# A Hyena block with a mixture of experts: step 3's second forward half behind batch 1's inverse, and the last two expert units in token halves

### What is the reference?

```python
h = layernorm(x) * (1 + ca) + sa
res = depthwise_conv3((h @ w_in.T + b_in).transpose(0, 2, 1))
x_n, v = res.reshape(B, ORDER + 1, D, L)[:, :-1], res.reshape(B, ORDER + 1, D, L)[:, -1]
for n in range(ORDER):
    y = irfft(rfft(v, 2 * L) * rfft(filt[n], 2 * L))[..., :L]
    v = y * x_n[:, n]
x = x + ga * (v.transpose(0, 2, 1) @ w_out.T + b_out)
h = layernorm(x) * (1 + cb) + sb
scores = sigmoid(h @ gate_weight.T)
combine = top6_of_best_4_groups(scores + correction)      # weights scaled to 2.5
moe = sum(combine[:, e] * ((silu(h @ g_e.T) * (h @ u_e.T)) @ d_e.T) for e in range(32))
x = x + gb * (moe + (silu(h @ g_s.T) * (h @ u_s.T)) @ d_s.T)
```

### What was edited?

In step 3, TensorE's second forward half goes behind batch 0's inverse, batch 0's output projection and batch 1's inverse, and the 24 filling products that stood behind the projection are gone. ScalarE splits the spectra of (3, 0) before it copies the odd part of the second half, and VectorE folds the second half behind batch 0's norm and batch 1's gate. The loops over the last two batches on four engines are written out. The last two expert units go in halves of 256 tokens, with sums in banks 0 and 1, their own turn, addition and store; unit 16's first half is split by VectorE and its second by GpSimd.

```diff
...
         def before(u):
 
             return u - USLOTS if u >= USLOTS else max(r for r in range(NU) if r % USLOTS == u % USLOTS) - NU
+
+        LAST_UNIT = (B - 1, PAIRS)
+        HALVES = (slice(0, LH), slice(LH, L))
 
         def half_slot(u):
             return HSLOTS - 1 if u == PAIRS else u % (HSLOTS - 1)
...
             sp.wait_ge(comb_kept, 16 * B)
             with sp.Fori(2, B) as b:
                 spread_weights(b, False)
-            store(B)
-            sp.wait_ge(stored, 16 * B)
+            for i in range(2):
+                sp.wait_ge(tail_out, i + 1)
+                sp.dma_start(out[B - 1, i * LH:(i + 1) * LH].rearrange("(j p) d -> p j d", p=P),
+                             x[:, B - 1, 2 * i:2 * i + 2]).then_inc(stored, 16)
+            sp.wait_ge(stored, 16 * (B + 1))
 
         @block.gpsimd
         def _(pool):
...
             def experts(b):
 
                 for u in range(NU):
+                    if (b, u) == LAST_UNIT:
+                        pool.wait_ge(tail_hi, 2)
+                        gp.tensor_tensor(act_lo[:, half_slot(u), HALVES[1]], act[:, u % USLOTS, HALVES[1]],
+                                         act_hi[:, half_slot(u), HALVES[1]].bitcast(F32), ALU.subtract).then_inc(tail_lo_odd, 1)
+                        return
+                    if (b, u + 1) == LAST_UNIT:
+                        pool.wait_ge(act_hi_done, unit(b, u))
+                        for cut in HALVES:
+                            gp.tensor_tensor(act_lo[:, half_slot(u), cut], act[:, u % USLOTS, cut],
+                                             act_hi[:, half_slot(u), cut].bitcast(F32), ALU.subtract).then_inc(tail_lo_first, 1)
+                        continue
                     pool.wait_ge(act_hi_done, unit(b, u))
                     gp.tensor_tensor(act_lo[:, half_slot(u)], act[:, u % USLOTS], act_hi[:, half_slot(u)].bitcast(F32),
                                             ALU.subtract).then_inc(act_lo_done, 1)
...
             for u in range(RAW):
                 weigh_raw(u)
             experts(0)
-            with pool.Fori(1, B) as b:
+            for b in range(1, B):
                 experts(b)
 
         @block.scalar
...
                 if s == 0:
                     for b in range(HB, B):
                         h_channels(b)
+                if s == STEPS - 1:
+                    spectra_and_weights(s, 0)
                 copy_odd(NK + NK * s + 1, bank[STEP_ODD[1]])
                 if s == 0:
                     for m in range(HB, B):
...
                 if s < 2:
                     for m in step_projections(s):
                         project(m)
-                if s:
+                if 0 < s < STEPS - 1:
                     spectra_and_weights(s, 0)
 
             def normalise(b, tiles=range(NJ)):
...
                 silu(0, u)
             experts(0, True)
             experts(1, False)
-            with act_e.Fori(2, B) as b:
+            for b in range(2, B):
                 experts(b, False)
-            high(B, -1)
-            moe_sum(B)
+            u = PAIRS
+            act_e.wait_ge(down_mm, unit(B - 1, half_before(u)))
+            for i, cut in enumerate(HALVES):
+                act_e.wait_ge(tail_act, i + 1)
+                sc.activation(act_hi[:, half_slot(u), cut], act[:, u % USLOTS, cut], ACT.Copy).then_inc(tail_hi, 1)
+            act_e.wait_ge(down_mm, unit(B - 1, u - 2))
+            act_e.wait_ge(moe_tr, B - 1)
+            gate_column = modT[:, GB, B - 1:B]
+            sc.activation(moe_t[:], bank[6][:], ACT.Copy, scale=gate_column).then_inc(moe_done, 1)
+            for i, cut in enumerate(HALVES):
+                act_e.wait_ge(tail_down, i + 1)
+                sc.activation(silu_shared[:, cut], bank[i][:, 0:LH], ACT.Copy, scale=gate_column).then_inc(tail_sum, 1)
 
         @block.vector
         def _(dve):
...
             multiply_spectra(LAST, 0)
             gate(LAST - 1, 0)
             add_products(LAST, 0)
-            fold_step(LAST, 1)
             residual(0)
             tile_stats(0)
             norm_scale(slice(0, NJ), norm_tables(1, NJ))
             normalise(0)
             gate(LAST - 1, 1)
+            fold_step(LAST, 1)
             multiply_spectra(LAST, 1)
             add_products(LAST, 1)
             dve.wait_ge(tables_done, 1)
...
                         dve.wait_ge(gated_done, PAIRS * b + u + 1 - RAW)
                         ve.tensor_tensor(act[:, u % USLOTS], bank[GATE_BANKS[u % USLOTS]][:], act[:, u % USLOTS],
                                          ALU.mult).then_inc(act_done, 1)
+                    elif (b, u) == LAST_UNIT:
+                        dve.wait_ge(silu_done, unit(b, u))
+                        for cut in HALVES:
+                            ve.tensor_tensor(act[:, u % USLOTS, cut], bank[UP_BANKS[u % USLOTS]][:, cut], silu_shared[:, cut],
+                                             ALU.mult).then_inc(tail_act, 1)
+                        dve.wait_ge(tail_act, 1)
+                        dve.wait_ge(tail_hi, 1)
+                        ve.tensor_tensor(act_lo[:, half_slot(u), HALVES[0]], act[:, u % USLOTS, HALVES[0]],
+                                         act_hi[:, half_slot(u), HALVES[0]].bitcast(F32), ALU.subtract).then_inc(tail_lo_even, 1)
                     else:
                         dve.wait_ge(silu_done, unit(b, u))
                         ve.tensor_tensor(act[:, u % USLOTS], bank[UP_BANKS[u % USLOTS]][:], silu_shared[:],
...
 
             experts(0, True)
             experts(1, False)
-            with dve.Fori(2, B) as b:
+            for b in range(2, B):
                 experts(b, False)
             output(B)
+            dve.wait_ge(out_done, B)
+            for i in range(2):
+                dve.wait_ge(tail_turned, i + 1)
+                done = x[:, B - 1, 2 * i:2 * i + 2].rearrange("p j d -> p (j d)")
+                ve.tensor_tensor(done, bank[2 + i][:, 0:LH], done, ALU.add).then_inc(tail_out, 1)
 
         @block.tensor
         def _(pe):
...
                     to_tokens(s)
                     for m in step_projections(s):
                         project(m)
-                step_forward(s)
+                step_forward(s, range(NK) if s < STEPS - 1 else (0,))
                 if s == 1:
                     for m in step_projections(1):
                         project(m)
                 if s == 1:
                     pe.wait_ge(inv_in, 32)
-                if s:
+                if s == STEPS - 1:
+                    back(s - 1, 0)
+                    attention_out(0)
+                    back(s - 1, 1)
+                    step_forward(s, (1,))
+                elif s:
                     for b in step_batches(s - 1):
                         back(s - 1, b)
             def batch_tokens(b):
...
                 three(bank[GATE_BANKS[u % USLOTS]][:], halves(w_hi, w_lo, slice(None), u, 0), tokens, True, True).then_inc(gate_mm, 1)
                 three(bank[UP_BANKS[u % USLOTS]][:], halves(w_hi, w_lo, slice(None), u, 1), tokens, True, True).then_inc(up_mm, 1)
 
-            attention_out(0)
-            fill(bank[6], inv_hi, 24)
             turn_norm(0, 1)
             attention_out(1)
             pe.wait_ge(late_in, 16)
...
                 if isinstance(b, int) and NU * b + d == 0:
                     pe.wait_ge(x1_done, HB + 1)
                 three(bank[6][:], halves(w_hi, w_lo, slice(None), u, 2), (act_hi[:, half_slot(u)], act_lo[:, half_slot(u)]),
-                      u == 0, u == NU - 1).then_inc(down_mm, 1)
+                      u == 0, u == NU - 1 or (b, d) == (B, -LAG)).then_inc(down_mm, 1)
 
             def turn_sum(b):
 
...
             experts(1, False)
             pe.wait_ge(comb_t_done, B)
             pe.wait_ge(h2_lo_done, B)
-            with pe.Fori(2, B) as b:
+            for b in range(2, B):
                 experts(b, False)
-            for d in range(-LAG, 0):
-                down(B, d)
-            turn_sum(B)
+            down(B, -LAG)
+            pe.wait_ge(tail_act, 2)
+            for i, cut in enumerate(HALVES):
+                u = PAIRS - 1
+                pe.wait_ge(tail_lo_first, i + 1)
+                three(bank[i][:, 0:LH], halves(w_hi, w_lo, slice(None), u, 2),
+                      (act_hi[:, half_slot(u), cut], act_lo[:, half_slot(u), cut]), True, False)
+            for i, cut in enumerate(HALVES):
+                u = PAIRS
+                pe.wait_ge((tail_lo_even, tail_lo_odd)[i], 1)
+                three(bank[i][:, 0:LH], halves(w_hi, w_lo, slice(None), u, 2),
+                      (act_hi[:, half_slot(u), cut], act_lo[:, half_slot(u), cut]), False, True).then_inc(tail_down, 1)
+                if i == 0:
+                    turn_sum(B)
+            for i in range(2):
+                pe.wait_ge(tail_sum, i + 1)
+                for j in range(2):
+                    last = te.transpose(bank[2 + i][:, j * P:(j + 1) * P], silu_shared[:, (2 * i + j) * P:(2 * i + j + 1) * P],
```

(5 more changed lines are left out.)

### What did one profiled run look like?

The page is one execution under the profiler, slowest core; times in us unless marked ns, Lnnn a source line. Parts: engine busy times, 40 slices in busy tenths (PEclk is TensorE's granted clock), DMA queues, the critical chain, the costliest instruction groups (busy, mean ns, idle before and its releaser), DMA issues.

```text
span 278.6 us, 4449 instructions
## 1 busy us (share of the span) xinstructions
PE 251.2 (90%) x1305; PEld 204.3 (73%) x1305; DVE 214.7 (77%) x497; ACT 151.5 (54%) x286; POOL 172.6 (62%) x149
## 2 busy tenths in 40 slices
PE   1798798988999997978999989999979999999993
PEld 0776785785979975967787768786758888888871
DVE  0899799899999799796799579999377665666650
ACT  2289665765457125049984655544464554655450
POOL 1335977995978937084788745554555656655661
PEclk9999999999999999999999999999999999999999
DMA  4897003112020200298341254541398543348501
GB/s 151 199 410 289 0 1 68 47 56 58 2 56 2 58 0 0 69 184 157 103 95 40 87 152 114 144 119 49 83 159 165 153 132 114 94 131 144 121 0 38
DMA packets 18066, 28.17 MB, mean 101 GB/s; under 512 B 3193, under 2 KB 7934, under 8 KB 17534
## 3 DMA queue, kind: packets, MB, share of 16 engines
q1 hardware_dynamic: 17470, 23.74, 34.5%
q0 software_dynamic: 576, 4.19, 4.0%
HBM read 26.62 MB, written 1.31 MB: 100 GB/s over the span
## 4 chain that ended last, share of the span: by engine, by line
DVE 28%; POOL 25%; issue 22%; PE 12%; ACT 8%; DMA 2%; POOLq 1%; SPq 1%; DVEq 0%
POOL act_lo L516 23%; PE bank L1123 3%; PE bank L1125 3%; PE bank L1124 3%; DVE stats L783 2%; DVE y L904 2%; DMA x<-in_x 2%; DVE bank L907 2%; DVE act L1088 2%; ACT xhat L676 1%; DVE gates L863 1%; ACT v L584 1%; POOL w_lo L466 1%; DVE act L1092 1%; DVE v L921 1%
## 5 line engine op out<-in xcount | busy, mean ns | idle before, releaser
L516 POOL TENSOR_TENSOR act_lo<-act,act_hi 128x512 fp32r<-128x512 f32 x68 | 87.9, 1295 | 56.8 <-ACT act_hi L718 56.4
L1088 DVE TENSOR_TENSOR act<-bank,pair_weights 128x512 f32<-128x512 f32 x62 | 42.8, 690 | 30.4 <-PE bank L1125 22.0
L1123 PE MATMUL bank<-tok_hi,w_lo 128*128 128x512 f32 (+1 forms) x136 | 55.3, 407 | 3.3 <-DVE y L915 1.7
L729 ACT ACTIVATE bank<-bank 128x512 f32<-128x512 f32 x62 | 36.1, 582 | 39.5 <-PE bank L1125 39.3
L718 ACT ACTIVATE act_hi<-act 128x512 fp32r<-128x512 f32 x68 | 42.5, 625 | 26.4 <-DVE act L1092 25.2
L1125 PE MATMUL bank<-tok_hi,w_hi 128*128 128x512 f32 (+1 forms) x136 | 53.6, 394 | 0.0
L1124 PE MATMUL bank<-tok_lo,w_hi 128*128 128x512 f32 (+1 forms) x136 | 53.6, 394 | 0.0
L1092 DVE TENSOR_TENSOR act<-bank,act 128x512 f32<-128x512 f32 x62 | 42.9, 692 | 5.9 <-ACT bank L729 1.9
L1123 PEld LDWEIGHTS bank<-tok_hi,w_lo 128*128 128x128 f32 x136 | 25.6, 188 | 10.1 <-DVE act L1092 2.8
L1123 PE MATMUL bank<-act_hi,w_lo 128*128 128x512 f32 x68 | 27.8, 409 | 4.0 <-ACT moe_t L723 2.5
L1125 PEld LDWEIGHTS bank<-tok_hi,w_hi 128*128 128x128 f32 x136 | 25.6, 188 | 6.1
(11 more groups left out here) (171 smaller groups left out, 518.7 us busy)
## 6 DMA issues: line engine op xcount, KB each, us to landing
pair_weights<-comb_rows SPq DMA_DIRECT2D x128, 128.0 KB, 3.2
w_stage<-in_w_experts SPq DMA_DIRECT2D x8, 384.0 KB, 3.2
x<-in_x SPq DMA_DIRECT2D x4, 256.0 KB, 5.8
fwd_hi<-in_fwd_hi POOLq DMA_DIRECT2D x1, 1024.0 KB, 5.3
fwd_lo<-in_fwd_lo POOLq DMA_DIRECT2D x1, 1024.0 KB, 7.9
inv_hi<-in_inv_hi POOLq DMA_DIRECT2D x1, 1024.0 KB, 9.8
inv_lo<-in_inv_lo POOLq DMA_DIRECT2D x1, 1024.0 KB, 12.2
out<-x SPq DMA_DIRECT2D x4, 256.0 KB, 2.5
```

The costliest lines, as they stand in the source:

```text
L516: gp.tensor_tensor(act_lo[:, half_slot(u)], act[:, u % USLOTS], act_hi[:, half_slot(u)].bitcast(F32), ALU.subtract).then_inc(act_lo_done, 1)
L729: sc.activation(gate[:] if u < PAIRS else silu_shared[:], gate[:], ACT.Silu).then_inc(silu_done, 1)
L1088: ve.tensor_tensor(act[:, u % USLOTS], bank[UP_BANKS[u % USLOTS]][:], pair_weights[:, u % WSLOTS], ALU.mult).then_inc(gated_done, 1)
L1123: te.matmul(dst, sl, mh, start=start, stop=False)
```

### What were the times without the change?

| quantity | before |
| --- | --- |
| median of 3 runs | 278.72 us (277.25 to 278.85) |
| the profiled execution's own time | 280.42 us |
| its span in the trace | 278.6 us |
| TensorE busy | 251.2 us (90%) |
| VectorE busy | 214.7 us (77%) |
| GpSimd busy | 172.6 us (62%) |
| ScalarE busy | 151.5 us (54%) |
| granted TensorE clock, all 40 slices | 9 tenths or more |

### Did it help?

Slower: a run takes 0.56% more time than it did.

The changed kernel takes 280.15 us (median of 11 runs, 278.97 to 281.28) where the kernel before takes 278.85 us in the same job; the ratio is 1.0056, with a 95% interval of 1.0031 to 1.0082. By the medians it is slower by 1.3 us.

The account below looks back on a forecast made before the run. The prediction took VectorE to carry the chain in step 3's first stretch, with GpSimd's wait then delaying the last product sum. Terms: 278.7 + 2.8 - 1.4 (tail) - 0.2 (loops) = 279.9 us, range 276.6 to 282.4.

Parts of the forecast that it names:

- The win ahead of it: Step 3, batch 0's inverse started earlier: gate from 92.07 to about 90.9, residual from 95.9 to about 93.0.
- 275 us would be left if GpSimd's wait cost nothing: Whole kernel: the time forecast should GpSimd's wait for the moved forward half in step 3 cost nothing, 275 us.
- The loss through GpSimd: Step 3: routing tables ahead of (3, 0)'s sums wait for the moved half; last product sum near 108.3, not 105.45.
- The pieces up to the odd copy's end: Step 3: half ends near 98.5, then fills 0.9, two sums of 1.28, split 0.6, odd copy 0.6: 103.3.
- The tail in halves: Kernel's end, GpSimd's last splits to the store, 5.7 us: work in halves takes about 1.4 us less.
- the forecast's own stretch: Kernel's end, from GpSimd's last pair of splits at 270.14 to the store at 275.87: 5.7 us.
- three half passes: Tail: three passes in half width of 0.63 us each, ending at 272.0.
- The written-out loops: Unrolled loops: 0.2 us gained at most, since TensorE is full there.
- The lower clock: TensorE, idle without fill about 100 to 108, returns at lower clock: 282.5 us; over 1% slower given 0.24.
- Lost and carried to the end: Expert work starts behind step 3's last product sum, so about 2.8 us are lost and stay lost to the end.
- the sum of 279.9 us: Whole kernel: 278.7 + 2.8 (step 3) - 1.4 (tail) - 0.2 (loops) = 279.9 us.

### Why the prediction held, and where its terms were off

The main cause. The changed kernel takes 280.15 us against 278.85 because moving step 3's second forward half behind batch 1's inverse also held up GpSimd, whose next work in its own order, the fills of the routing tables, waits for all forward products. GpSimd stood 5.37 us, from 91.85 to 97.22, with the sums of step 3's first half behind that wait; ScalarE's odd copy stood behind those sums, and VectorE's fold behind the copy, idle for 4.54 us. With the tables put behind the sums, and nothing else changed, the kernel took 275.7 us, 4.45 us less. By the Trainium skill, PSUM — Partial Sum Buffer, section "Engine vs sequencer instructions", the queues of ScalarE, VectorE and GpSimd are strictly first in, first out. The trace agrees: the product sums of step 3's first half were finished when the residual started at 91.47, and GpSimd's sums on them started at 98.22, behind three fills.

Point by point:

- *The win ahead of it* was forecast as a gate 1.2 us and a residual 2.9 us earlier. Measured from step 3's first forward product, they came 1.33 and 3.21 us earlier. It was real, but not worth anything where GpSimd held the next step; with the tables behind the sums the last product sum came 1.00 us earlier than before. The forecast's remark that 275 us would be left if GpSimd's wait cost nothing fits that run's 275.7.
- *The loss through GpSimd* was forecast as 2.8 us at the last product sum. It measured 2.76, and 2.94 us of time with step 3's new order alone (281.61 against 278.67 us). This step carried the forecast, by the path that it named. (The pieces up to the odd copy's end add up to 103.2 us, where 103.3 was written; measured from the mark and put on the times of before it was 103.1.)
- *The tail in halves* was forecast as 1.4 us less. From VectorE's product of the last expert pair to the end of the span it went from 10.33 to 9.04 us, 1.29 less; loops and tail without step 3's new order took 277.29 us, 1.38 less. The size was met partly by luck. On the forecast's own stretch, from GpSimd's last splits to the last store's start, 5.73 us became 4.9, only 0.8 less; three half passes took 2.31 us and not 1.89. Most of the other 0.5 came from the last store, which is half as large and landed 1.9 us after its start in place of 2.3: a gain that the forecast did not name.
- *The written-out loops* were forecast to give up to 0.2 us. They gave nothing that can be seen: with loops and tail changed and step 3 as before, VectorE's product of the first expert pair that it weighs came 0.02 us later than before, counted from a mark in step 1, and that of the last pair, 61 pairs on, 0.01 us later. The Trainium skill, Runtime: NRT & Kernel Launch, section "Instruction fetch mechanics", says that taken branches can stall the fetching of code, and that kernels therefore prefer to be fully unrolled where they can; here no cost of the loops is seen beside TensorE's products, and the measurement decides.
- *The lower clock* was named as the way to 282.5 us and left out of the sum. It came: the granted clock was 0.66 from 98.7 to 107.1 and 0.54 from 107.1 to 112.0, and the first 12 expert products took 4.9 us. It cost 0.92 us at the first expert unit: the loss against the kernel before grew from 2.75 us at GpSimd's next sums to 3.67 there. It cost nothing that the times show: with filling products put back the clock stayed at 1.00 and the time at 280.19 us. So the fall of the clock was seen, and its price at the end was wrong.
- *"Lost and carried to the end"* missed for the same reason. Of the 3.67 us at the first expert unit, 2.29 were left at the last pair. Traces show where the rest went: around the first units of batches 1 and 2, where VectorE waits for the weights of the expert pairs to arrive from DMA. The kernel before lost time of its own there: in batch 1, the weights of its second pair landed 8.09 us after the batch's routing weights were sent out, against 6.68 in the changed kernel, and from its first product to its third VectorE took 5.41 us against 4.46. That is hardly the chance of one trace: all four kernels with step 3's new order took 4.45 or 4.46 us there, and the two with step 3 as before 5.41 and 5.27. It is not the delay either, since the kernel with the tables behind the sums, which comes early, has it too. Why those loads land sooner stays open, and so does the rest of what was given back.

In the traces the terms are +2.76 at the last product sum, +0.92 by the clock, -1.38 given back and -1.29 in the tail, +1.0 us in all, where the times give +1.3. So the sum of 279.9 us was near partly by luck: the omitted clock loss and the part given back later, each about a microsecond, came out against each other.

### What carries over to other kernels?

When work is moved back on one engine, look for every wait on a count that includes it, also on engines that the edit does not touch: here a helper's table fill, 0.9 us of work that VectorE needs only behind its last product sum, turned a gain into a loss. With the fill behind the sums the new order of step 3 is worth 1.6 us (275.7 us against 277.29 with the loops and the tail alone); with the fill ahead of them it costs 2.9 (281.61 against 278.67). The fill belongs behind the work that the chain needs. And a stand shown far downstream (VectorE for ScalarE's copy) is to be followed back through each engine's own order until it reaches a wait that another order would not have.

### What did the runs show of the hardware?

A pass in half width costs more than half: GpSimd's split of 128x256 took 0.73 us where that of 128x512 took 1.30, and VectorE's addition 0.42 where it took 0.69. The prediction's three half passes of 0.63 us were 2.31 us in all (271.16 to 273.47).

A pass of VectorE took far longer beside one of GpSimd: with the tables behind the sums, a normalisation pass of 128x128 took 1.23 us while GpSimd's split of 128x512 ran, and ended with it, where it took 0.34 to 0.35 with GpSimd idle. That is one pass in one trace, and no run varied it.

What a stretch at the lower clock costs is not read from TensorE alone: 12 products took 4.9 us at a granted clock of 0.54 and 2.8 at 1.00, and the kernels took 280.15 and 280.19 us.
